# Joining the last two stages of a transformer's first layer to the opening projections of its second

### Which function is being tuned?

```python
x = L0_attn_x                                   # (8, 512, 128)
xn = _layernorm(x, axis=-1)
s = _L0_attn_ref(xn, ...)                       # 16 heads of 8, softmax over 512, q and k normalised
g = _silu(_L0_ffn_ref(xn, ...))                 # top-1 routing, 8 experts
x = x + s * g
xn = _layernorm(x, axis=-1)
s = _L1_attn_ref(xn, ...)                       # below
g = _silu(_L1_ffn_ref(xn, ...))                 # below
x = x + s * g

def _L1_attn_ref(x, Wq, Wk, Wv, Wout, betas):   # 16 heads of 64, segments of 64 tokens
    q, k, v = x @ Wq.T, x @ Wk.T, x @ Wv.T      # reshaped to heads and segments
    def step(carry, seg):
        mem, z = carry
        q, k, v = seg
        sq = jax.nn.elu(q) + 1.0
        sk = jax.nn.elu(k) + 1.0
        z = z + sk.sum(axis=-2, keepdims=True)
        scores = jnp.einsum('bhsd,bhtd->bhst', q, k) * scale
        att_dot = jnp.einsum('bhst,bhtv->bhsv', jax.nn.softmax(scores, axis=-1), v)
        att_mem = jnp.einsum('bhsd,bhdv->bhsv', sq, mem) / jnp.einsum('bhsd,bhdv->bhsv', sq, z)
        mem = mem + jnp.einsum('bhsd,bhsv->bhdv', sk, v)
        att = gate * att_mem + (1.0 - gate) * att_dot
        y = att.reshape(B, SEG, H * DV) @ Wout.T
        return ((mem, z), y)

def _L1_ffn_ref(x, w_gate, w_up, w_down):       # fp4_linear: operands quantised in blocks of 16
    gate = fp4_linear(x, w_gate)                # 128 -> 352
    y = fp4_linear(x, w_up)
    h = jax.nn.silu(gate) * y
    return fp4_linear(h, w_down)                # 352 -> 128
```

### What does the change do?

The two stages without attention are taken out of the list of stages and written out by hand (`tensor_tail`, `scalar_tail`, `vector_tail`, `sync_tail`), with the 24 fills of batch 0 put between their pieces. Gate and up matmuls use two pairs of PSUM banks in turn; fills use banks 0, 1 and 2; the feed-forward part of batch 7 ends in two halves, with the first scores of the second layer ahead of the second half's down projection. The memset blocks and the barriers after them are gone: the memsets stand in GpSimd's stages behind semaphores. The second layer's buffers for q, k and v lie where the first layer's attention had its own.

```diff
+        attention0 = ExitStack()
+
+        def sba(name, shape, dt=F32):
+            return sb(name, shape, dt, scope=attention0)
+
+        probs0 = sba("probs0", [P, 4, 2 * TOK])
+        o_sb = sba("o_sb", [P, GROUPS0, TOK])
...
+        attention0.close()
+
+        front1 = ExitStack()
+        RING = 4
+        q_t = sb("q_t", [P, 2, NSEG, GH, DK], scope=front1)
+        k_t = sb("k_t", [P, 2, NSEG, GH, DK], scope=front1)
+        v_stage = sb("v_stage", [P, 2, 512], scope=front1)
+        v_rows = sb("v_rows", [P, RING, PAIRS, 2, VW], scope=front1)
+        mem_g = sb("mem_g", [P, GH, VW], scope=front1)
...
-        z0, z0_range = semaphores("ones0", "set", scope=layer0)
-        with nc.Block() as block:
-            @block.gpsimd
-            def _(g):
-                g.memset(v_aug[:], 0.0).then_inc(z0.set, 1)
-                g.wait_ge(z0.set, 1)
-                g.memset(v_aug[:, :, :, HD0:HD0 + 1], 1.0).then_inc(z0.set, 1)
...
+            if nxt is not None and not attn:
+                g.memset(v_aug[:], 0.0).then_inc(z.set0, 1)
+                g.wait_ge(z.set0, 1)
+                g.memset(v_aug[:, :, :, HD0:HD0 + 1], 1.0).then_inc(z.set0, 1)
...
+        TAIL_COUNTS = counts(STAGES), counts(STAGES + TAIL[:1]), counts(STAGES + TAIL)
+        CHAIN_BANK, EARLY_DOWN, TURNED_BEFORE = 3, 4, (4, 3, 5)
+        PAIRS_BEFORE = ((6, 7), (4, 5), (6, 7), (4, 5))
+        PAIRS_LAST = ((6, 7), (3, 5), (6, 7), (3, 5))
+        TURNED_LAST = ((6, 7, 5), (4, 0, 1))
+        DOWN_LAST = (6, 5)
+        HALF = TOK // 2
...
+        def tensor_tail(pe, was, mid, end):
+
+            def first_fill(p):
+                if p == 0:
+                    pe.wait_ge(s.exp_done, was.exp_done)
+                if p >= A_SEGMENT:
+                    if p % A_SEGMENT == 2:
+                        pe.wait_ge(a.kept_dve, kept_by_dve(0, p - A_SEGMENT))
+                    else:
+                        pe.wait_ge(a.kept_act, kept_by_act(0, p - A_SEGMENT))
...
+            pe.wait_ge(s.xn1_t_done, was.xn1_t_done)
+            pe.wait_ge(s.xq_t_done, was.xq_t_done)
+            pe.wait_ge(s.ffn_done, was.ffn_done)
+            gate_up(0, was, PAIRS_BEFORE)
+            pe.wait_ge(s.o_kept, was.o_kept)
+            pe.wait_ge(s.on_done, was.on_done)
+            for i in range(TT):
+                mm = pe.transpose(bank[5][:, i * P:(i + 1) * P], o_sb[:, GROUPS0 - 1, i * P:(i + 1) * P], ident[:])
+            mm.then_inc(s.o_turned, 1)
+            first_fill(0)
+            first_fill(1)
+            pe.wait_ge(s.on_done, was.on_done + 1)
+            gate_up(1, was, PAIRS_BEFORE)
+            for i in range(TT):
+                mm = pe.transpose(bank[CHAIN_BANK][:, i * P:(i + 1) * P], on[:, i, :], ident[:])
+            mm.then_inc(s.on_turned, 1)
+            first_fill(2)
+            gate_up(2, was, PAIRS_BEFORE)
+            pe.wait_ge(s.on_t_done, was.on_t_done + 1)
+            for i in range(TT):
+                mm = pe.matmul(bank[CHAIN_BANK][:, i * P:(i + 1) * P], on_t[:, i * P:(i + 1) * P], out_t[:],
+                               start=True, stop=True)
+            mm.then_inc(s.proj_done, 1)
+            first_fill(3)
+            first_fill(4)
+            first_fill(5)
+            gate_up(3, was, PAIRS_BEFORE)
+            for p in range(6, 12):
+                first_fill(p)
+            pe.wait_ge(s.s0_done, was.s0_done + 1)
+            for i in range(TT):
+                pe.wait_ge(s.xn1_done, was.xn1_done + i + 1)
+                mm = pe.transpose(bank[CHAIN_BANK][:, i * P:(i + 1) * P], xn1[:, i, :], ident[:])
+            mm.then_inc(s.xn1_turned, 1)
+            first_fill(12)
+            first_fill(13)
+            pe.wait_ge(s.xq_done, was.xq_done + 10)
+            pe.wait_ge(s.xn1_t_done, was.xn1_t_done + 1)
+            for i in range(TT):
+                mm = pe.transpose(bank[CHAIN_BANK][:, i * P:(i + 1) * P], xq[:, i * P:(i + 1) * P], ident[:])
+            mm.then_inc(s.xq_turned, 1)
+            first_fill(14)
+            pe.wait_ge(s.xq_t_done, was.xq_t_done + 1)
+            pe.wait_ge(s.h_done, was.h_done + TT)
+            gate_up(0, mid, PAIRS_LAST)
+            for p in range(15, 18):
+                first_fill(p)
+            pe.wait_ge(s.hq_done, was.hq_done + 20)
+            for k in range(3):
+                turn_h(k, range(TT), TURNED_BEFORE[k]).then_inc(s.hq_turned, 1)
+            first_fill(18)
+            first_fill(19)
+            pe.wait_ge(s.hq_t_done, was.hq_t_done + 3)
+            gate_up(1, mid, PAIRS_LAST)
+            down(range(TT), EARLY_DOWN).then_inc(s.down_done, 2)
+            first_fill(20)
+            gate_up(2, mid, PAIRS_LAST)
+            first_fill(21)
+            first_fill(22)
+            gate_up(3, mid, PAIRS_LAST)
+            first_fill(23)
+            for h in range(2):
+                pe.wait_ge(s.hq_done, mid.hq_done + 10 * (h + 1))
+                if h == 0:
+                    pe.wait_ge(s.h_done, mid.h_done + TT)
+                else:
+                    pe.wait_ge(s.ffn_done, was.ffn_done + 1)
+                    pe.wait_ge(a.kept_act, 2 * FILLS)
+                tiles = range(2 * h, 2 * h + 2)
+                for k in range(3):
+                    turn_h(k, tiles, TURNED_LAST[h][k]).then_inc(s.last_turned, 1)
+                if h == 1:
+                    scores1(pe, 0)
+                pe.wait_ge(s.last_t_done, 3 * (h + 1))
+                down(tiles, DOWN_LAST[h]).then_inc(s.last_down, 1)
...
+        def vector_tail(v, was, mid, end):
...
+            v.tensor_copy(moe[:], of_batch(moe_all, LAST)).then_inc(s.moe_in, 1)
+            v.tensor_copy(slot_b[:], slot[:, bass.ds(LAST * TT, TT)]).then_inc(s.moe_in, 1)
+            gated(0, was, PAIRS_BEFORE)
+            v.wait_ge(s.o_turned, was.o_turned + 1)
+            o = bank[5].rearrange("p (i j w) -> p i j w", i=TT, j=HG)
+            den = den0[:].rearrange("p (i j) -> p i j", j=HG)
+            v.reciprocal(den, o[:, :, :, HD0]).then_inc(s.den_done, 1)
+            v.wait_ge(s.den_done, was.den_done + 1)
+            v.tensor_tensor(on[:, :, (GROUPS0 - 1) * 32:].rearrange("p i (j d) -> p i j d", j=HG),
+                            o[:, :, :, 0:HD0], den.unsqueeze(3).to_broadcast([P, TT, HG, HD0]), ALU.mult).then_inc(s.on_done, 1)
+            gated(1, was, PAIRS_BEFORE)
+            keep_v(v, 0, 0)
+            gated(2, was, PAIRS_BEFORE)
+            v.wait_ge(s.proj_done, was.proj_done + 1)
+            v.tensor_tensor(s0[:], bank[CHAIN_BANK].rearrange("p (a d) -> p a d", d=DIM), of_batch(xn_all, LAST),
+                            ALU.add).then_inc(s.s0_done, 1)
+            v.wait_ge(s.tanh_done, was.tanh_done + 1)
+            v.scalar_tensor_tensor(tanh0[:], tanh0[:], 1.0, moe[:], ALU.add, ALU.mult).then_inc(s.x1_steps, 1)
+            v.wait_ge(s.x1_steps, was.x1_steps + 1)
+            v.wait_ge(s.s0_done, was.s0_done + 1)
+            v.scalar_tensor_tensor(tanh0[:], tanh0[:], 0.5, s0[:], ALU.mult, ALU.mult).then_inc(s.x1_steps, 1)
+            v.wait_ge(s.x1_steps, was.x1_steps + 2)
+            v.wait_ge(s.x_in, was.x_in + 16)
+            v.tensor_tensor(x1[:], tanh0[:], x_b[:], ALU.add).then_inc(s.x1_done, 1)
+            v.wait_ge(s.x1_done, was.x1_done + 1)
+            moments_of(v, 1, x1, s.stats_c, s.moments_c, s.var_c, was.moments_c)
+            keep_v(v, 0, 1)
+            gated(3, was, PAIRS_BEFORE)
+            normalise(v, 1, x1, xn1, s.rstd_c, s.xn1_done, was.rstd_c)
+            v.wait_ge(s.xn1_done, was.xn1_done + TT)
+            quantise_divide(v, xn1[:].rearrange("p a d -> p (a d)"), xq[:], qmax_x[:], qscale_x[:], qrecip_x[:], s.xq_done, was.xq_done)
+            keep_v(v, 0, 2)
+            quantise_round(v, xq[:], xq_p[:], qscale_x[:], s.xq_done, was.xq_done + 5)
+            keep_v(v, 0, 3)
+            divide_h(0, was)
+            round_h(0, was)
+            keep_v(v, 0, 4)
+            v.tensor_copy(of_batch(x1_all, LAST), x1[:]).then_inc(s.x1_kept, 1)
+            divide_h(1, was)
+            round_h(1, was)
+            keep_v(v, 0, 5)
+            v.wait_ge(s.hq_turned, was.hq_turned + 3)
+            gated(0, mid, PAIRS_LAST)
+            gated(1, mid, PAIRS_LAST)
+            divide_h(0, mid)
+            keep_v(v, 0, 6)
+            gated(2, mid, PAIRS_LAST)
+            v.wait_ge(s.dtanh_done, was.dtanh_done + 1)
+            v.scalar_tensor_tensor(of_batch(ffn_all, FFN_BEFORE).rearrange("p a d -> p (a d)"), ffn[:], 1.0, bank[EARLY_DOWN],
+                                   ALU.add, ALU.mult).then_inc(s.ffn_done, 1)
+            round_h(0, mid)
+            gated(3, mid, PAIRS_LAST)
+            divide_h(1, mid)
+            keep_v(v, 0, 7)
+            round_h(1, mid)
+            for h in range(2):
+                v.wait_ge(s.last_tanh, h + 1)
+                v.scalar_tensor_tensor(of_batch(ffn_all, LAST).rearrange("p a d -> p (a d)")[:, h * HALF:(h + 1) * HALF],
```

(178 more changed lines are left out.)

204 lines of the change are left out of this document (82 added, 122 removed).

### What does the profiler show before the change?

The page is one execution under the profiler, slowest core; times in us unless marked ns, Lnnn a source line. Parts: engine busy times, 40 slices in busy tenths (PEclk is TensorE's granted clock), DMA queues, the critical chain, the costliest instruction groups (busy, mean ns, idle before and its releaser), DMA issues. The chain is left out here.

```text
span 1354.1 us, 35359 instructions
## 1 busy us (share of the span) xinstructions
PE 1139.4 (84%) x14369; PEld 689.8 (51%) x14369; DVE 859.6 (63%) x2181; ACT 804.9 (59%) x1337; POOL 224.3 (17%) x238
## 2 busy tenths in 40 slices
PE   6538979558888989889876589999999999999987
PEld 5325767322233333334334346666666666666665
DVE  6772031234587878778766427777777777777786
ACT  2203434168877877788761137676766666666775
POOL 3006300111111120120110001212111212121222
PEclk9999999769999999999995599999999999999998
DMA  9301301000000000000000033232223222222220
GB/s 267 98 0 35 89 20 30 27 1 4 12 7 9 16 8 9 14 9 9 8 16 0 1 81 79 68 70 65 67 65 74 64 68 63 69 67 69 69 53 11
DMA packets 179570, 60.69 MB, mean 45 GB/s; under 512 B 145256, under 2 KB 176338, under 8 KB 179408
## 3 DMA queue, kind: packets, MB, share of 16 engines
q1 hardware_dynamic: 177360, 54.71, 16.4%
q0 software_dynamic: 2048, 3.71, 1.0%
HBM read 33.30 MB, written 25.56 MB: 43 GB/s over the span
## 5 line engine op out<-in xcount | busy, mean ns | idle before, releaser
L1000 ACT ACTIVATE probs<-ps 128x1024 f32<-128x1024 f32 x256 | 252.7, 1031 | 18.0 <-PE ps L846 17.6
L860 PE MATMUL ps<-probs,v_aug 128*32 128x512 f32 x1024 | 145.5, 642 | 10.2 <-ACT probs L1000 10.2
L1636 POOL TENSOR_TENSOR att<-att,att_mem 128x512 f32<-128x512 f32 x56 | 71.5, 1277 | 384.8 <-DVE att_mem L1700 384.8
L846 PE MATMUL ps<-qk_t 32*128 32x512 f16 x512 | 96.0, 393 | 29.1 <-ACT probs L1000 26.6
L500 ACT ACTIVATE x<-ps,b_t 128x512 f32<-128x512 f32 (+2 forms) x88 | 50.3, 585 | 99.4 <-PE ps L446 98.1
L846 PEld LDWEIGHTS ps<-qk_t 32*128 32x128 f16 x512 | 23.4, 91 | 155.0 <-ACT probs L1000 90.5
L1583 ACT ACTIVATE att_t<-ps 64x256 f32<-64x256 f32 x256 | 96.1, 375 | 10.2 <-PE ps L1499 5.6
L1588 ACT ACTIVATE prob<-prob 128x512 f32<-128x512 f32 x64 | 40.4, 631 | 82.0 <-DVE prob L1672 82.0
L1600 ACT ACTIVATE sk<-ps 128x512 f32<-128x512 f32 x64 | 38.3, 598 | 67.2 <-PE ps L1428 66.7
L1409 PE MATMUL ps<-xn_t_all,wq_t 128*64 128x256 f32 x512 | 70.0, 394 | 8.7 <-ACT att_t L1583 3.6
L1668 DVE TENSOR_REDUCE smax<-ps 128x8 f32<-128x512 f32 x64 | 44.2, 690 | 49.5 <-PE ps L1422 49.4
(11 more groups left out here) (272 smaller groups left out, 2413.0 us busy)
## 6 DMA issues: line engine op xcount, KB each, us to landing
vd<-v_stage SPq DMA_DIRECT2D x256, 64.0 KB, 2.0
v_rows<-vd SPq DMA_DIRECT2D x256, 64.0 KB
xs<-zeros SPq DMA_DIRECT2D x1, 2240.0 KB, 10.6
rows<-xs SPq DMA_DIRECT2D x7, 320.0 KB, 5.2
ys<-rows SPq DMA_DIRECT2D x7, 320.0 KB, 2.5
x<-in_L_attn_x SPq DMA_DIRECT2D x8, 256.0 KB, 4.7
x_b<-in_L_attn_x SPq DMA_DIRECT2D x8, 256.0 KB, 2.8
out<-x_all SPq DMA_DIRECT2D x32, 64.0 KB, 2.0
```

The source lines that it names most:

```text
L846: mm = pe.matmul(bank[2 * (m % 2) + k], qk_t[rows_j, g, 1, kb * P:(kb + 1) * P], qk_t[rows_j, g, 0, :], start=True, stop=True)
L860: mm = pe.matmul(bank[4][32 * j:32 * j + 32, :], v_aug[:, kb, g * HG + j, :], probs0[:, (m - 1 + j // 2) % 4, j % 2 * TOK:(j % 2 + 1) * TO ...
L1000: act.activation(probs0[:, m % 4, :], ps[:, 2 * (m % 2):2 * (m % 2) + 2, :].rearrange("p a n -> p (a n)"), ACT.Exp, scale=SCALE0).then_inc ...
L1636: g.tensor_tensor(att[:, m % 2], att[:, m % 2], att_mem[:], ALU.add).then_inc(a.att_done, 1)
```

### What were the times without the change?

| what | us |
|---|---|
| median of 3 runs | 1349.52 (1348.58 to 1349.66) |
| the profiled execution's own time | 1355.94 |
| its span in the trace | 1354.1 |
| PE busy in the span | 1139.4 (84%) |
| VectorE (DVE) busy | 859.6 (63%) |
| ScalarE (ACT) busy | 804.9 (59%) |
| GpSimd (POOL) busy | 224.3 (17%) |

### What did the forecast say?

The prediction took chains, not an engine, to bound the kernel between 700 us and the second layer's first softmax maximum, with DVE's order setting the pace afterwards. 1349.5 - 34 - 2.8 + 4 = 1316.7 us; predicted 1316.5, between 1310 and 1323.

### What happened to the run time?

New time over old: 0.9756, so faster.

The change takes the kernel from 1349.05 us to 1315.76 us (medians of four runs each, 1348.05 to 1349.66 and 1314.91 to 1317.75). The ratio is 0.9756 with a 95% interval of 0.9739 to 0.9773, a gain of 33.3 us. The prediction was 1316.5 us, in a range from 1310 to 1323.

The account below looks back on a forecast made before the run.

Parts of the forecast that it names:

- That the joint was bound by chains: Between 700 us and the second layer's first softmax maximum: chains bind, no engine; PE busy 65.6, DVE 50.7 of 100 us.
- 39.6 us become a drain of 5 us: Last feed-forward transposes to first maximum, 39.6 us: drain, barriers and 24 fills go; half a drain, 5 us, remains.
- The V copies are paid by earlier starts: Before 763 us: eight V copies add about 5.5 us to DVE; second gate/up pair and earlier starts give about that back.
- 2.8 us at the opening: Kernel opening: the memset block costs 2.8 us (253.41 - 250.59) and leaves the path.
- 4 us for waits and the clock: Joint of the layers: V fills waiting for DVE and a lower PE clock after idle quantisations cost 4 us.
- The slower first segments: Second layer's first segments: matmuls slowed by a fallen PE clock, counted within the 4 us allowed for waits and clock.
- the terms of 34 and 4: Joint of the layers: 34 us saved between last transposes and first maximum, against 4 us lost to waits and clock.
- That the barrier between the layers is gone: Between the layers: barriers counted among what goes from the 39.6 us before the first maximum; no separate size given.
- The other side: In-order queues lock together at clock 0.5, costing over 37 us, ending near 1352 us; chance of slower 0.015.

### Why was the prediction right, and where its terms were not?

**The main cause.** The kernel gained 33.3 us (1349.05 to 1315.76, ratio 0.9756), mainly because the second layer's 24 opening projections and their copies now run on PE and ScalarE while VectorE quantises the feed-forward part of the last two batches. With these projections alone put back behind the feed-forward part, and everything else of the change kept, the ratio to the kernel before is 0.9978: 30 us of the gain are gone. In the traces, the stretch from the last transposes of `xq` ahead of the changed part (the mark) to the second layer's first softmax maximum is 104.1 us before, 70.7 after, and 101.6 with the projections put back.

Not all of these 30 us is the overlay. With the projections behind, VectorE stood 11.95 us ahead of the maximum, while SyncE issued loads of V rows. With eight of these loads moved behind the block's end as well, the ratio is 0.9916 and the stretch 94.8 us: about 22 of the 33 us are gone and 11 stay, with no projection under a quantisation. And VectorE still stood 6.90 us there. With the projections behind, the scores were done at 791.95, 90.5 us after the mark; the kernel after would have 69.7 with the shortest step between the blocks that a run showed, 0.32 us. So by an estimate from these rows the overlay is worth about 21 us of the stretch, and the rest of the rearrangement about 13.

What the rest consists of, the traces show in part. Up to the end of the last feed-forward product there were 74.1 us before, and 65.3 with the projections behind. Of these 8.8 us 3.7 are the halved drain, that is the chain from the last transposes to the last product (9.54 and 5.82 us); the other 5.1 lie ahead of it and were not taken apart. Behind the product, 2.2 us of barriers stood ahead of the first projection (772.56 to 774.79), then 27 us of projections. With the projections between the pieces of the feed-forward part, the product ends 69.4 us after the mark. So they cost 4.1 us where they now lie, and behind the product 1.35 us are left of 30.0.

**That the joint was bound by chains.** Right for three of the four stretches that the prediction read. PE was busy for 65.6 and VectorE for 50.7 of 100 us, one almost idle while the other worked. But in the last one, from 780 to 800 us, PE was busy for 20.00 of 20 us at a clock of 0.99: there the projections filled PE, and what could be gained was to lay them under something else. VectorE's busy time over the whole kernel is unchanged (859.6 and 859.3 us), and only its idle time fell.

**39.6 us become a drain of 5 us.** The prediction took the time from the last feed-forward transposes to the first maximum, 39.6 us, and left half a drain of it at full clock, 5 us. It is 7.7 us. Two things lengthen it, both shown by runs. The clock was 0.66 of full there; the last down projection took 2.93 us, and 1.60 us in the run whose extra matmuls held the clock at 1.00. And SyncE's loads hold the end of the block (below). With both taken away, in the kernel with the extra matmuls and the later loads, it was 4.3 us, so the 5 us hold for the case that the prediction named.

**The V copies are paid by earlier starts.** Right in kind, and better than even. From the mark to the end of the last quantisation it is 64.5 us before (698.47 to 762.97) and 63.0 after (696.09 to 759.08), eight V copies included. That the second pair of gate/up banks, which the prediction named as a source, does much of this is not shown: with one pair the stretch grew by 0.6 us in one trace, that of the fastest of four executions, and the timed runs (1321.23 us, ratio 0.9775) leave room for more.

**2.8 us at the opening.** Right: VectorE's wait there fell from 6.53 to 3.73 us, and rose to 6.53 again with the memset block and its barrier put back.

**4 us for waits and the clock.** The size fits the clock alone. With the clock held up by the extra matmuls, the last product came 4.0 us earlier, 1.6 of them ahead of the end of the last quantisation and 2.4 in the drain. The slower first segments that the prediction counted in did not come: from the first to the second maximum it was 9.12 us before (802.60 to 811.72) and 7.40 after (766.82 to 774.22), and 7.4 to 8.8 in the six other traces. Before, PE waited 1.51 us there for the V rows; in the kernel after it doesn't, as their loads are issued ahead of the first maximum.

**The total.** It came out closer than its terms, and that is in part luck. For the stretch the terms of 34 and 4 give 30 us, and the traces show 33.4: 31.9 behind the last transposes, where 9 us were allowed for drain, waits and clock and 7.7 came, and 1.5 ahead of them, where the prediction took the V copies to be about paid for. Ahead of the mark the traces show 2.4 us for the 2.8 forecast, and behind the first maximum another 2.4 us that no term had. That makes 38.2 us where the prediction had 32.8, and the timed runs show 33.3. The traced execution of before is 6.9 us above its median and that of after 2.0, so this excess of the traces hides what the terms left out.

**That the barrier between the layers is gone.** This step failed, at small cost. The prediction counted the barriers among what goes. The program text has none left between the layers, but VectorE still starts the second layer's block only when SyncE is through with its part of the first. In the kernel after, SyncE's twelve loads of V rows, 8.13 us from 757.99 on, are issued by 766.12, while VectorE was done at 765.47 and started at 766.82. From the last load's issue to VectorE's start it was 0.70 us here and 0.69 to 0.70 in the four other kernels without an explicit barrier in which SyncE came last, with the start as early as 765.56 and as late as 803.11. In the kernel before, this did not bite, as the V stores and loads stood in the second layer's own block. With extra matmuls to hold the clock, VectorE stood 3.98 us at the meeting; with eight of the loads moved behind it as well, 0.32 us, and the ratio is 0.9687. With an explicit barrier put back as well, the distance from the last load's issue was 1.44 us, 0.74 more.

**The other side.** The prediction priced queues that lock together at 1352 us, with a small chance. Nothing of the kind is in the trace: the largest PE waits for a V copy are two that sum to 4.0 us, both under a quantisation.

**What stays open.** The traces stand for one execution each. The mark came between 694.2 and 701.5 us in the kernel after and the five others whose program is the same up to there, so some 7 us of scatter lie ahead of everything that was changed. Which of the terms above is too large in the trace of before, and by how much, is not settled. The ratios with one pair of banks (0.9775) and with the barriers put back (0.9753) have intervals that overlap the change's own, so their costs in the stretch, 0.6 and 1.1 us, rest on one trace each. With the extra matmuls and the later loads the interval (0.9638 to 0.9736) overlaps that of the extra matmuls alone (0.9704 to 0.9773), so that the 3.7 us which moving the loads gave in the stretch reach the total is not shown.

### What carries over to other kernels?

Where two phases stand one behind the other and each leaves idle what the other uses, overlaying them can be worth most of the shorter one: here 27 us of projections came to cost 4. After such a change look for who arrives last at the ends of program blocks, DMA issuing queues included. The sign of it here was idle time of VectorE put down to the block's own line, with SyncE's DMA issues ending just before. A gain ahead of such a meeting can be swallowed unless the last one to arrive gets faster too: of 4.0 us 1.4 arrived. And a run that takes the main part of a change back can bring in a cost of its own, as the 11.95 us of waiting did here; look at its trace before its whole loss is put down to that part.

### What did the runs show of the hardware?

VectorE and SyncE meet where a program block ends, without a barrier in the program text. In five kernels VectorE's first instruction of the next block began 0.69 to 0.70 us after SyncE's last DMA issue of the block; where SyncE was done 2.5 us ahead of VectorE, VectorE went on after 0.32 us.

Issuing alone is work in series on SyncE: twelve loads of 64 KB took 8.13 us in the kernel after and 7.87 with the projections behind, 0.66 to 0.68 us each, while the median time from issue to landing was 2.7 us. The Trainium skill, "Perfetto Trace Analysis", in the section "DMA Instruction — HWDGE (DVE, Sync)", says that the profiled span of such an instruction ends when the sequencer is free for the next one and leaves out the movement of the data. The rows agree: a span takes 0.68 us, and a landing comes about 2 us behind its end.

The granted clock (1.00 is the level of 2.4 GHz, 0.5 that of 1.2; between them a stretch holds both) answered to what PE did before it. It was 0.66 between 750 and 765 us with PE busy 8.53 of 15 us. With extra matmuls whose results nobody reads PE was busy 12.23 of 15 us, and the clock was 1.00. The last twelve matmuls of the down projection took 2.93 us in the first case and 1.60 in the second. The Trainium skill, "TensorE: Matmul & The Clock Gate", in the section "What's actually happening", describes a gate on PE's clock that is set by how busy PE has recently been; these two traces agree.
